# A recommendation tower's tail: early blocks' sums joined on VectorE, dense inputs stacked for rounded matmuls, the last block turned behind both

## The chip, the cores and the metric

The kernel runs on one core of one Trainium2 chip. TensorE (PE in the profile) multiplies matrices into PSUM, its weight loads are listed apart as PEld. VectorE (DVE), ScalarE (ACT) and GpSimd (POOL) do elementwise work, and SyncE (SP) issues transfers. Each engine runs its own instruction stream in order and meets the others at semaphores. The metric is the device time of one execution in microseconds (us), the median of several runs.

## The reference

512 examples each look up 32 embeddings of 32 numbers. Two layers of a compressed interaction network (CIN) follow: products of all pairs of fields are mixed with a filter and clipped at zero. Each layer's output is summed over the embedding dimension d, which gives 128 numbers per layer. These 256 numbers and 16 dense inputs go through a small top network.

```python
for W in filters:                       # filter_0, filter_1
    z = jnp.einsum('bhd,bmd->bhmd', x0, prev)
    b, h, m, d = z.shape
    z = z.reshape(b, h * m, d)
    cur = jax.nn.relu(jnp.einsum('bpd,pn->bnd', z, W[0]))
    prev = cur
    outs.append(cur)
z = jnp.sum(jnp.concatenate(outs, axis=1), axis=-1)
...
h = jnp.concatenate([z, dense_ctx], axis=1)        # 256 + 16
h = jnp.maximum(h @ W_top1 + b_top1, 0.0)          # 512, "H1"
h = jnp.maximum(h @ W_top2 + b_top2, 0.0)          # 256, "H2"
y = h @ W_top3
```

## The kernel before, in words

The 512 examples are four blocks of 128 (BLOCKS), the 32 embedding coordinates eight groups of four (TD), and one block with one group is a tile, so there are 32 tiles (NT), eight to a block (PER_BLOCK). Every engine runs the same loop over pairs of tiles, written out as 16 steps a tile; tables such as PRODUCT and LAYER1 say at which step of which tile each piece of the next tiles' layer 1 is issued. This order is fixed by hand.

At the start GpSimd gathers the rows of blocks 0 and 1, one indirect transfer for each field (line 294). While it does so SP loads the weights, ScalarE rounds the filter w2 to w2_hi (line 385) and VectorE forms w2_lo, what the rounding left (line 478). When block 0 is there, ScalarE stages the first tile (line 394).

Within a tile, layer 1 is five products on VectorE (line 488), each followed by a matmul on TensorE into the bank acc1 (line 631). Layer 2 is the mixing: 16 steps with two banks each and three matmuls a bank (lines 644 to 646), in fp32r, a rounded form of fp32, as hi times hi, hi times lo and lo times hi. TensorE also makes transposes for a later tile (line 622). The mixed banks are weighted and added by VectorE in even steps (line 525, into acc2_v), and in odd steps by ScalarE (line 436), whose terms GpSimd adds (lines 322, 328, 333, into acc2_p). At the end of each tile VectorE clips both and adds them to the block's totals sum2_v and sum2_p (line 241); each holds for a block ED = 2 tiles of 128x128, examples on partitions. The last tile's GpSimd work is done partly by VectorE (last_terms, lines 540 to 546).

The tail begins when TensorE has done its last mixing matmul. `turn(t)` adds a block's four tiles (two of sum2_v, two of sum2_p) and transposes them at once, by four fp32 matmuls with the identity into 128 columns of acc1 (line 670). Blocks 0 to 2 are turned first. Then comes the first half of H1 for its four groups of 128 outputs: the layer-1 sums by 128 rows of W_top1 (line 689), and the dense inputs by its last 16 rows (line 691). The last block is turned after that, ScalarE copies acc1 to sums[:, 1] (line 458), and the second half of H1 follows (line 696), then ScalarE's bias and clip (line 462), H2 (line 701) and the output (line 707). The banks of H1 are the oldest mixing banks, so the first half waits for the engines that still read them.

Of the kernel before, what the change touches and what calls it, by code (L numbers as in the profile page):

```python
# [30 lines left out]
F32 = mybir.dt.float32  # L31
F32R = mybir.dt.float32r
# [70 lines left out]
def tower(nc, a, tables, out):  # L103
    with ExitStack() as ctx:
# [19 lines left out]
        w2_lo = sb("w2_lo", [P, G, COLS], F32R)  # L124
        dense = sb("dense_sb", [DENSE, B])
        bias1 = sb("bias1", [P, H1 // P])
        bias2 = sb("bias2", [P, H2 // P])
        w_top1 = sb("w_top1_sb", [P, K1T, H1])
        w_top2 = sb("w_top2_sb", [P, H1 // P, H2])
# [16 lines left out]
        sum2_p = sb("sum2_p", [P, BLOCKS, ED, N2])  # L146

        sums = sb("sums", [P, 2, B])
        hid1 = sb("hid1", [P, H1 // P, B])
# [18 lines left out]
        s_w2_in = sem("s_w2_in")  # L168
        s_top_in = sem("s_top_in")
        s_gather = sem("s_gather")  # L170
        s_out = sem("s_out")
# [23 lines left out]
        s_sum2_p = sem("s_sum2_p")  # L195
        s_sums1 = sem("s_sums1")
        s_turned = sem("s_turned")
        s_sums2 = sem("s_sums2")
# [48 lines left out]
        def _(sp):  # L247
# [5 lines left out]
            sp.dma_start(w2[:], a["w2"]).then_inc(s_w2_in, 16)  # L253
            sp.dma_start(dense[:], a["dense"]).then_inc(s_top_in, 16)
            sp.dma_start(bias1[:], a["b_top1"]).then_inc(s_top_in, 16)
            sp.dma_start(bias2[:], a["b_top2"]).then_inc(s_top_in, 16)
            sp.dma_start(w_top3[:], a["w_top3"]).then_inc(s_top_in, 16)
            sp.dma_start(w_top1[:, 0:2], a["w_top1"][0:2 * P].rearrange("(k p) n -> p k n", p=P)
                         ).then_inc(s_top_in, 16)
            sp.dma_start(w_top1[0:DENSE, 2], a["w_top1"][2 * P:]).then_inc(s_top_in, 16)  # L260
            sp.dma_start(w_top2[:], a["w_top2"].rearrange("(k p) n -> p k n", p=P)).then_inc(
                s_top_in, 16)

            def shift(tile):
# [21 lines left out]

        TOP_IN = 7 * 16

# [92 lines left out]
        def _(act):  # L381

            act.wait_ge(s_w2_in, 16)
            for g in range(0, G, 2):
                nc.scalar.activation(w2_hi[:, g:g + 2], w2[:, g:g + 2], ACT.Copy).then_inc(
                    s_w2_hi, 1)

            def stage(tile, pair, p):
# [66 lines left out]


            act.wait_ge(s_turned, 1)
            nc.scalar.activation(sums[:, 1], acc1[:], ACT.Copy).then_inc(s_sums2, 1)
            act.wait_ge(s_top_in, TOP_IN)
# [10 lines left out]
        def _(dve):  # L470
            for total in (sum1, sum2_v, sum2_p):
                nc.vector.memset(total[:], 0.0).then_inc(s_zeroed, 1)
            nc.vector.memset(rolled[3 * F:, J - 1], 0.0).then_inc(s_zeroed, 1)
            dve.wait_ge(s_w1_in, 32)
            nc.vector.tensor_tensor(w1[:], w1[:], w1_back[:], ALU.add).then_inc(s_w1, 1)
            for n, g in enumerate(range(0, G, 2)):
# [3 lines left out]
                                            s_w2_lo, 1)  # L480
            dve.wait_ge(s_zeroed, 4)

# [67 lines left out]
            def sum_relu2_p(tile, pair, par):  # L550
# [4 lines left out]
                add_relu(nc.vector, sum2_p, acc2_p[:, par], pair).then_inc(s_sum2_p, 1)  # L555

            def pair_of_tiles(pair):
                for p in range(2):
                    tile = 2 * pair + p
                    for s in range(STEPS):  # L560
# [11 lines left out]
                        if live(tile) and s % WAYS == 0:  # L572
                            add_step(tile, p, s)
                        if isinstance(tile, int) and tile == NT - 1 and s == 1:

                            dve.wait_ge(s_sum1, NT)
                            nc.vector.tensor_reduce(
                                out=sums[:, 0].rearrange("p (t b) -> p t b", t=BLOCKS),
                                in_=sum1[:].rearrange("p t (d b) -> p t b d", d=TD), op=ALU.add,
                                axis=AXX).then_inc(s_sums1, 1)  # L580
# [9 lines left out]
        def _(pe):  # L590
# [72 lines left out]

            def turn(t):
                tiles = PER_BLOCK * (t + 1)
                pe.wait_ge(s_sum2_v, tiles)
                pe.wait_ge(s_sum2_p, tiles)
                for n, (part, c) in enumerate((part, c) for part in (sum2_v, sum2_p)
                                              for c in range(ED)):
                    last = nc.tensor.matmul(acc1[:, P * t:P * (t + 1)], part[:, t, c], ident[:],  # L670
                                            start=n == 0, stop=n == 2 * ED - 1)
                return last


            pe.wait_ge(s_sum1, NT)
            for t in range(BLOCKS - 1):
                turn(t)
            pe.wait_ge(s_top_in, TOP_IN)
            pe.wait_ge(s_sums1, 1)
            for m in range(H1 // P):  # L680
# [5 lines left out]
                if m == 3:  # L686
# [3 lines left out]
                                 stop=False)  # L690
                nc.tensor.matmul(banks_h1[m][:], w_top1[0:DENSE, 2, cut], dense[:], start=False,  # L691
                                 stop=False)
            turn(BLOCKS - 1).then_inc(s_turned, 1)
            pe.wait_ge(s_sums2, 1)
            for m in range(H1 // P):
                nc.tensor.matmul(banks_h1[m][:], w_top1[:, 1, m * P:(m + 1) * P], sums[:, 1],  # L696
                                 start=False, stop=True).then_inc(s_h1, 1)
# [67 lines left out]
```

## Time and profile before

| what | value |
|---|---|
| median of 3 runs | 983.12 us (982.19 to 985.49) |
| the profiled execution | 985.05 us, span of its instructions 983.2 us |
| busy TensorE / weight loads | 914.3 / 663.1 us |
| busy VectorE / ScalarE / GpSimd | 761.8 / 637.4 / 756.9 us |
| mean granted TensorE clock | 0.993 of full speed |

The span runs from the first to the last instruction of the profiled execution; its own time is 1.85 us longer. Times inside the span are counted from its start. A busy share is an average over the whole span, so it tells little of the last 30 us, which is where most of the edit lies. In the trace every fp32 matmul is two instructions and two weight loads, and an fp32r matmul is one of each. The ends of matmuls are modelled, so distances between starts are read rather than single durations.

### The profile page before, as it was taken

The page shows a single profiled execution, that of the slowest core. Times are in us where ns is not written, and L with a number is a line of the kernel's source. Part 1 is how long each engine was busy: PE and PEld are TensorE (multiplying, and loading weights), DVE is VectorE, ACT ScalarE, POOL GpSimd, SP SyncE. Part 2 cuts the span into 40 slices and gives each one's busy share as a digit, 9 for nine tenths or more (in the row PEclk, how much of TensorE's full clock was granted, in tenths as well). Part 3 has the DMA queues.
Part 4 walks back from the last instruction along what each step waited for, and adds up shares of the span by engine and source line. Part 5 has one row for each costly group of instructions (what it writes and reads, how often), then busy time and mean ns, then how long its engine had stood idle before and what let it go on. Part 6 is the DMA issues. An engine that isn't in the chain of part 4 may idle for free.

```text
span 983.2 us, 18069 instructions
## 1 busy us (share of the span) xinstructions
PE 914.3 (93%) x3596; PEld 663.1 (67%) x3596; DVE 761.8 (77%) x2350; ACT 637.4 (65%) x2188; POOL 756.9 (77%) x421
## 2 busy tenths in 40 slices
PE   0059999999999999999999999999999999999998
PEld 0027777777777777777677777777777767777763
DVE  3026988988888888888878888888988788888880
ACT  2006767676777767677677767677777767676761
POOL 6777877677788888988988888988876767677760
PEclk9999999999999999999999999999999999999998
DMA  5032111111111111212211111222111111111000
GB/s 173 12 96 55 40 42 45 52 51 51 53 45 41 42 41 46 54 53 53 53 50 40 40 42 43 53 53 53 51 51 37 39 34 42 51 51 51 1 1 0
DMA packets 34293, 46.20 MB, mean 47 GB/s; under 512 B 11329, under 2 KB 14145, under 8 KB 34146
## 3 DMA queue, kind: packets, MB, share of 16 engines
q1 hardware_dynamic: 30178, 43.89, 16.1%
q0 software_dynamic: 4096, 2.11, 1.4%
q8 instruction: 6, 0.10, 0.0%
q14 instruction: 13, 0.11, 0.0%
HBM read 6.10 MB, written 0.00 MB: 6 GB/s over the span
## 4 chain that ended last, share of the span: by engine, by line
PE 85%; DVE 6%; issue 3%; POOL 3%; SPq 1%; DMA 1%; DVEq 0%; ACT 0%; POOLq 0%
PE bank L644 22%; PE bank L646 22%; PE bank L645 22%; PE acc L631 14%; POOL rows L294 3%; DVE acc_v L525 3%; PE bank L622 2%; DVE z L488 1%; SPq L272 1%; PE bank L701 1%; PE bank L696 1%; DMA rolled<-x_rep 0%; PE acc L670 0%; PE bank L691 0%; DVE sum_v L241 0%
## 5 line engine op out<-in xcount | busy, mean ns | idle before, releaser
L322 POOL TENSOR_TENSOR acc_p<-acc_p,terms 128x1024 f32<-128x1024 f32 x223 | 550.4, 2468 | 154.2 <-ACT terms L436 151.2
L525 DVE SCALAR_TENSOR_TENSOR acc_v<-bank,scale,acc_v 128x128 f32<-128x128 f32 x1984 | 534.7, 340 | 134.0 <-PE bank L646 133.6
L436 ACT ACTIVATE terms<-bank,scale 128x128 f32<-128x128 f32 x1792 | 486.6, 382 | 204.5 <-PE bank L646 204.5
L644 PE MATMUL bank<-w_hi,cur_hi 128*128 128x512 f32 x1024 | 471.6, 461 | 2.9 <-DVE acc_v L525 2.8
L646 PE MATMUL bank<-w_hi,cur_lo 128*128 128x512 f32 x1024 | 406.8, 397 | 0.0
L645 PE MATMUL bank<-w_lo,cur_hi 128*128 128x512 f32 x1024 | 405.8, 396 | 0.0
L644 PEld LDWEIGHTS bank<-w_hi,cur_hi 128*128 128x128 f32 x1024 | 193.7, 189 | 86.4 <-DVE acc_v L525 38.7
L645 PEld LDWEIGHTS bank<-w_lo,cur_hi 128*128 128x128 f32 x1024 | 194.4, 190 | 76.1 <-issue 37.3
L646 PEld LDWEIGHTS bank<-w_hi,cur_lo 128*128 128x128 f32 x1024 | 193.7, 189 | 46.5
L631 PE MATMUL acc<-z,w 128*128 128x512 f32 x320 | 172.3, 621 | 16.1 <-DVE z L488 11.5
L488 DVE TENSOR_TENSOR z<-rolled,x_rep 128x512 f32<-128x512 f32 x160 | 138.4, 865 | 45.2 <-DMA rolled<-x_rep 43.2
L436 ACT ACTIVATE acc_p<-bank,scale 128x128 f32<-128x128 f32 x256 | 69.5, 382 | 58.5 <-PE bank L646 58.5
L631 PEld LDWEIGHTS acc<-z,w 128*128 128x128 f32 x320 | 56.1, 194 | 40.6 <-DVE z L488 25.0
L294 POOL DMA_INDIRECT rows<-in_tbl,ids_sb x64 | 63.3, 990 | 22.5 <-issue 17.2
L294 POOL DMA_INDIRECT next_rows<-in_tbl,next_ids x64 | 72.4, 1132 | 10.4 <-issue 4.7
L622 PE MATMUL bank<-ident_sb,staged 128*128 128x128 f32 x128 | 20.1, 282 | 46.9 <-ACT staged L394 46.9
L394 ACT ACTIVATE staged<-rows 128x512 f32 (+1 forms) x32 | 38.4, 1199 | 30.3 <-POOLq L354 29.2
L622 PEld LDWEIGHTS bank<-ident_sb,staged 128*128 128x128 f32 x128 | 16.5, 146 | 52.0 <-issue 48.0
L328 POOL TENSOR_TENSOR acc_p<-acc_p 128x512 f32<-128x512 f32 x31 | 44.6, 1438 | 3.3 <-DMA rows<-in_tbl,ids_sb 1.7
L409 ACT ACTIVATE x_rep<-bank 128x512 f32<-128x512 f32 x32 | 20.7, 645 | 16.0 <-PE bank L622 16.0
L333 POOL TENSOR_TENSOR acc_p<-acc_p 128x256 f32<-128x256 f32 x31 | 22.8, 735 | 3.6 <-POOL acc_p L328 2.3
L494 DVE SCALAR_TENSOR_TENSOR cur_lo<-acc,cur_hi 128x512 fp32r<-128x512 f32 x32 | 21.7, 678 | 4.5 <-ACT cur_hi L416 4.5
(42 smaller groups left out, 185.6 us busy)
## 6 DMA issues: line engine op xcount, KB each, us to landing
rolled<-x_rep SPq DMA_DIRECT2D x512, 64.0 KB, 2.0
rolled<-x_rep SPq DMA_DIRECT2D x32, 192.0 KB, 2.5
w<-in_w SPq DMA_DIRECT2D x1, 2048.0 KB, 10.0
rows<-in_tbl,ids_sb POOLq DMA_INDIRECT x64, 2.5
w_top_sb<-in_w_top SPq DMA_DIRECT2D x2, 512.0 KB, 8.1
next_rows<-in_tbl,next_ids POOLq DMA_INDIRECT x64, 2.5
w<-in_w_forth SPq DMA_DIRECT2D x1, 320.0 KB, 3.2
w_back<-in_w_back SPq DMA_DIRECT2D x1, 320.0 KB, 3.5
```

What stands on the lines that cost most here:

```text
L294: nc.gpsimd.indirect_dma_start(out=dest[:, f, :], out_offset=None, in_=tables[f], in_offset=bass.IndirectOffsetOnAxis(ap=of_ids[:, f:f + 1 ...
L322: nc.gpsimd.tensor_tensor(acc4_p[:, par], acc4_p[:, par], terms[:, place], ALU.add).then_inc(s_added_p, 1)
L328: nc.gpsimd.tensor_tensor(acc4_p[:, par, :, 0:2], acc4_p[:, par, :, 0:2], acc4_p[:, par, :, 2:4], ALU.add).then_inc(s_folded, 1)
L394: nc.scalar.activation(staged[:], src.to_broadcast([P, TD, Q, F]), ACT.Copy).then_inc(s_staged, 1)
L436: last = nc.scalar.activation(dest[:, c, hh], bank[:, N2 * hh:N2 * (hh + 1)], ACT.Copy, scale=scale[:, par, h, d:d + 1])
L488: nc.vector.tensor_tensor(z1[:, j], rolled[:, j], x_rep[:], ALU.mult).then_inc(s_z1, 1)
L525: nc.vector.scalar_tensor_tensor(out=total, in0=src, scalar=x_h, in1=total, op0=ALU.mult, op1=ALU.add).then_inc(s_added_v, 1)
L622: last = nc.tensor.transpose(x_t[:, P * d:P * (d + 1)], staged[:, d].rearrange("p q f -> p (q f)"), ident[:])
L631: nc.tensor.matmul(acc1[:], w1[:, j], z1[:, j], start=j == 0, stop=j == J - 1).then_inc(s_l1, 1)
L644: nc.tensor.matmul(bank[:], hi, w2_hi[:, g], start=True, stop=False)
L645: nc.tensor.matmul(bank[:], hi, w2_lo[:, g], start=False, stop=False)
L646: nc.tensor.matmul(bank[:], lo, w2_hi[:, g], start=False, stop=True).then_inc(s_mixed, 1)
```

## The change

- `add_blocks_done`: in step 1 of tile 30, VectorE adds sum2_p to sum2_v for blocks 0 to 2 (768 columns) and then the two halves of the result (384 columns) into done2. Each of these blocks is then turned by one matmul instead of four.
- The dense inputs are stacked three times on 96 partitions, at partitions 0, 32 and 64, with zeros between (two memsets ahead of the others, six loads behind a wait for them). ScalarE rounds the stack and its weights to fp32r, and VectorE replaces one part of each by what the rounding left: the parts of the inputs are hi, lo, hi, those of the weights hi, hi, lo. One fp32r matmul over 96 rows stands where one fp32 matmul over 16 rows stood.
- The copy of acc1 to sums[:, 1] is split: blocks 0 to 2 after their turn, block 3 after its own.
- The last block is still turned by four matmuls behind the first half of H1, and now also waits for the copy of the other blocks.

```diff
-        dense = sb("dense_sb", [DENSE, B])
+        dense = sb("dense_sb", [3 * F, B])
+        dense_f = sb("dense_f", [3 * F, B], F32R)
+        w_dense = sb("w_dense", [3 * F, H1])
+        w_dense_f = sb("w_dense_f", [3 * F, H1], F32R)
...
+        done2 = sb("done2", [P, BLOCKS - 1, N2])
...
-            sp.dma_start(dense[:], a["dense"]).then_inc(s_top_in, 16)
...
-            sp.dma_start(w_top1[0:DENSE, 2], a["w_top1"][2 * P:]).then_inc(s_top_in, 16)
...
+            sp.wait_ge(s_zeroed, 2)
+            for r in range(0, 3 * F, F):
+                sp.dma_start(dense[r:r + DENSE], a["dense"]).then_inc(s_dense_in, 16)
+                sp.dma_start(w_dense[r:r + DENSE], a["w_top1"][2 * P:]).then_inc(s_dense_in, 16)
...
+            act.wait_ge(s_dense_in, DENSE_IN)
+            nc.scalar.activation(dense_f[:], dense[:], ACT.Copy).then_inc(s_dense_hi, 1)
+            nc.scalar.activation(w_dense_f[:], w_dense[:], ACT.Copy).then_inc(s_dense_hi, 1)
...
+            last = P * (BLOCKS - 1)
             act.wait_ge(s_turned, 1)
-            nc.scalar.activation(sums[:, 1], acc1[:], ACT.Copy).then_inc(s_sums2, 1)
+            nc.scalar.activation(sums[:, 1, 0:last], acc1[:, 0:last], ACT.Copy).then_inc(
+                s_sums2, 1)
+            act.wait_ge(s_turned, 2)
+            nc.scalar.activation(sums[:, 1, last:], acc1[:, last:], ACT.Copy).then_inc(s_sums2, 1)
...
-            for total in (sum1, sum2_v, sum2_p):
-                nc.vector.memset(total[:], 0.0).then_inc(s_zeroed, 1)
+            for part in (dense, w_dense, sum1, sum2_v, sum2_p):
+                nc.vector.memset(part[:], 0.0).then_inc(s_zeroed, 1)
...
+            dve.wait_ge(s_dense_hi, 1)
+            nc.vector.tensor_tensor(dense_f[F:2 * F], dense[F:2 * F],
+                                    dense_f[F:2 * F].bitcast(F32), ALU.subtract).then_inc(
+                                        s_dense_f, 1)
+            dve.wait_ge(s_dense_hi, 2)
+            nc.vector.tensor_tensor(w_dense_f[2 * F:], w_dense[2 * F:],
+                                    w_dense_f[2 * F:].bitcast(F32), ALU.subtract).then_inc(
+                                        s_dense_f, 1)
...
+            def add_blocks_done():
+
+                n, tiles = BLOCKS - 1, PER_BLOCK * (BLOCKS - 1)
+                dve.wait_ge(s_sum2_v, tiles)
+                dve.wait_ge(s_sum2_p, tiles)
+                nc.vector.tensor_tensor(sum2_v[:, 0:n], sum2_v[:, 0:n], sum2_p[:, 0:n],
+                                        ALU.add).then_inc(s_done2, 1)
+                dve.wait_ge(s_done2, 1)
+                nc.vector.tensor_tensor(done2[:], sum2_v[:, 0:n, 0], sum2_v[:, 0:n, 1],
+                                        ALU.add).then_inc(s_done2, 1)
...
+                        if isinstance(tile, int) and tile == NT - 2 and s == 1:
+                            add_blocks_done()
...
             pe.wait_ge(s_sum1, NT)
+            pe.wait_ge(s_done2, 2)
             for t in range(BLOCKS - 1):
-                turn(t)
+                last = nc.tensor.matmul(acc1[:, P * t:P * (t + 1)], done2[:, t], ident[:],
+                                        start=True, stop=True)
+            last.then_inc(s_turned, 1)
+
             pe.wait_ge(s_top_in, TOP_IN)
+            pe.wait_ge(s_dense_f, 2)
             pe.wait_ge(s_sums1, 1)
...
-                nc.tensor.matmul(banks_h1[m][:], w_top1[0:DENSE, 2, cut], dense[:], start=False,
+                nc.tensor.matmul(banks_h1[m][:], w_dense_f[:, cut], dense_f[:], start=False,
                                  stop=False)
-            turn(BLOCKS - 1).then_inc(s_turned, 1)
+
+            t = BLOCKS - 1
+            pe.wait_ge(s_sum2_v, NT)
+            pe.wait_ge(s_sum2_p, NT)
             pe.wait_ge(s_sums2, 1)
+            parts = [part[:, t, c] for part in (sum2_v, sum2_p) for c in range(ED)]
+            for n, part in enumerate(parts):
+                last = nc.tensor.matmul(acc1[:, P * t:P * (t + 1)], part, ident[:], start=n == 0,
+                                        stop=n == len(parts) - 1)
+            last.then_inc(s_turned, 1)
+            pe.wait_ge(s_sums2, 2)
```

## Rows read from the trace of the kernel before

**Rows 1.** The page: the chain of work that ended last, shares of the span by engine.
```profile
PE 85%; DVE 6%; issue 3%; POOL 3%; SPq 1%; DMA 1%; DVEq 0%; ACT 0%; POOLq 0%
```

**Rows 2.** That chain in order of time, the tail: start us, us, what.
```profile
952.90 2.68 PE acc L670 x24
955.58 0.86 PE bank L689 x2
...
963.81 1.77 PE acc L670 x8
966.26 5.97 PE bank L696 x8
972.23 6.87 PE bank L701 x16
979.09 1.82 PE bank L707 x4
```

**Rows 3.** Busy time by windows: stretch, us, five engines, PEclk, DMA share, GB/s.
```profile
937.00:938.00 1.00, 0.11 (x1) 0.11 (x2) 1.00 (x5) 0.60 (x3) 1.00 (x1) 1.00 0.00 0
962.00:964.00 2.00, 2.00 (x6) 0.56 (x5) 0.00 (x0) 0.00 (x0) 0.00 (x0) 1.00 0.00 0
964.00:966.00 2.00, 1.57 (x8) 1.27 (x7) 0.00 (x0) 0.39 (x1) 0.00 (x0) 0.51 0.00 0
...
970.00:972.00 2.00, 2.00 (x5) 0.83 (x4) 0.00 (x0) 1.28 (x2) 0.00 (x0) 0.78 0.00 0
```

**Rows 4.** Timeline of the tail: start, us, instructions, and idle time before with its releaser.
```profile
954.52 1.23 DVE L540 TENSOR_TENSOR acc_p<-acc_p,terms 128x1024 f32<-128x1024 f32 x1
...
956.37 0.29 PEld L691 LDWEIGHTS bank<-dense_sb,w_top_sb 16*128 16x128 f32 x2 [0.76 <-issue]
...
956.97 0.42 DVE L241 SCALAR_TENSOR_TENSOR sum_p<-acc_p,sum_p 128x256 f32<-128x256 f32 x1
...
965.61 0.60 ACT L458 ACTIVATE sums<-acc 128x512 f32<-128x512 f32 x1 [11.12 <-PE acc L670]
```

**Rows 5.** The chain in order of time, one mixing matmul of tile 30.
```profile
898.14 0.24 PE bank L644
```

**Rows 6.** The page's costliest groups: line, operation, shapes, count | busy us, mean ns | idle before.
```profile
L436 ACT ACTIVATE terms<-bank,scale 128x128 f32<-128x128 f32 x1792 | 486.6, 382 | 204.5 <-PE bank L646 204.5
```

**Rows 7.** Timeline around the first steps of tile 30, on VectorE, GpSimd and TensorE.
```profile
906.21 0.70 DVE L488 TENSOR_TENSOR z<-rolled,x_rep 128x512 f32<-128x512 f32 x1
907.79 2.16 DVE L525 SCALAR_TENSOR_TENSOR acc_v<-bank,scale,acc_v 128x128 f32<-128x128 f32 x8 [0.88 <-PE bank L646]
...
906.44 1.62 POOL L328 TENSOR_TENSOR acc_p<-acc_p 128x512 f32<-128x512 f32 x1
908.14 0.74 POOL L333 TENSOR_TENSOR acc_p<-acc_p 128x256 f32<-128x256 f32 x1
...
908.99 1.02 PE L631 MATMUL acc<-z,w 128*128 128x512 f32 x2
```

**Rows 8.** Timeline around 848, two tiles earlier, on the same three engines.
```profile
847.80 2.67 DVE L488 TENSOR_TENSOR z<-rolled,x_rep 128x512 f32<-128x512 f32 x1
...
847.52 2.39 POOL L322 TENSOR_TENSOR acc_p<-acc_p,terms 128x1024 f32<-128x1024 f32 x1 [0.29 <-ACT terms L436]
...
850.51 1.13 PE L631 MATMUL acc<-z,w 128*128 128x512 f32 x2 [0.89 <-DVE z L488]
```

**Rows 9.** Timeline of the start, on VectorE, GpSimd and ScalarE.
```profile
13.75 4.63 DVE L478 TENSOR_TENSOR w_lo<-w,w_hi 128x1024 fp32r<-128x1024 f32 x4 [7.09 <-ACT w_hi L385]
14.24 1.55 POOL L294 DMA_INDIRECT rows<-in_tbl,ids_sb  x1 [0.30 <-issue]
16.09 1.97 POOL L294 DMA_INDIRECT rows<-in_tbl,ids_sb  x1 [0.31 <-issue]
18.37 0.94 POOL L294 DMA_INDIRECT rows<-in_tbl,ids_sb  x1 [0.30 <-issue]
...
45.71 1.07 ACT L394 ACTIVATE staged<-rows 128x512 f32<-128x512 f32 x1 [29.16 <-POOLq L354]
```

More of the change, by code:

```diff
@@ L124, in tower @@
         w2_lo = sb("w2_lo", [P, G, COLS], F32R)
-        dense = sb("dense_sb", [DENSE, B])
+        dense = sb("dense_sb", [3 * F, B])
+        dense_f = sb("dense_f", [3 * F, B], F32R)
+        w_dense = sb("w_dense", [3 * F, H1])
+        w_dense_f = sb("w_dense_f", [3 * F, H1], F32R)
         bias1 = sb("bias1", [P, H1 // P])
         bias2 = sb("bias2", [P, H2 // P])
-        w_top1 = sb("w_top1_sb", [P, K1T, H1])
+        w_top1 = sb("w_top1_sb", [P, 2, H1])
         w_top2 = sb("w_top2_sb", [P, H1 // P, H2])
@@ L169, in tower @@
         s_top_in = sem("s_top_in")
+        s_dense_in = sem("s_dense_in")
         s_gather = sem("s_gather")
@@ L196, in tower @@
         s_sums1 = sem("s_sums1")
+        s_dense_hi = sem("s_dense_hi")
+        s_dense_f = sem("s_dense_f")
+        s_done2 = sem("s_done2")
         s_turned = sem("s_turned")
@@ L257, in _ @@
             sp.dma_start(w_top3[:], a["w_top3"]).then_inc(s_top_in, 16)
-            sp.dma_start(w_top1[:, 0:2], a["w_top1"][0:2 * P].rearrange("(k p) n -> p k n", p=P)
+            sp.dma_start(w_top1[:], a["w_top1"][0:2 * P].rearrange("(k p) n -> p k n", p=P)
                          ).then_inc(s_top_in, 16)
-            sp.dma_start(w_top1[0:DENSE, 2], a["w_top1"][2 * P:]).then_inc(s_top_in, 16)
             sp.dma_start(w_top2[:], a["w_top2"].rearrange("(k p) n -> p k n", p=P)).then_inc(
                 s_top_in, 16)
+            sp.wait_ge(s_zeroed, 2)
+            for r in range(0, 3 * F, F):
+                sp.dma_start(dense[r:r + DENSE], a["dense"]).then_inc(s_dense_in, 16)
+                sp.dma_start(w_dense[r:r + DENSE], a["w_top1"][2 * P:]).then_inc(s_dense_in, 16)
             def shift(tile):
@@ L285, in _ @@
             sp.wait_ge(s_out, 16)
-        TOP_IN = 7 * 16
+        TOP_IN = 5 * 16
+        DENSE_IN = 6 * 16
         @block.gpsimd
@@ L480, in _ @@
                                             s_w2_lo, 1)
-            dve.wait_ge(s_zeroed, 4)
+            dve.wait_ge(s_dense_hi, 1)
[6 more added lines that the diff above has]
+                                        s_dense_f, 1)
+            dve.wait_ge(s_zeroed, 6)
             def product1(tile, j):
@@ L661, in _ @@
             over_pairs(pe, pair_of_tiles)
[L664 to L672, printed above, removed]
             pe.wait_ge(s_sum1, NT)
+            pe.wait_ge(s_done2, 2)
             for t in range(BLOCKS - 1):
-                turn(t)
+                last = nc.tensor.matmul(acc1[:, P * t:P * (t + 1)], done2[:, t], ident[:],
+                                        start=True, stop=True)
+            last.then_inc(s_turned, 1)
             pe.wait_ge(s_top_in, TOP_IN)
+            pe.wait_ge(s_dense_f, 2)
             pe.wait_ge(s_sums1, 1)
```

## The prediction

> **What bounds the kernel now.** I read the page first. In the chain of work that ended last, TensorE (PE) holds most of the span [rows 1]; an idle VectorE (DVE), ScalarE (ACT) or GpSimd (POOL) is therefore worth nothing by itself, and a change pays only where it shortens what PE runs, or what PE waits for. Then I read that chain in order of time from the last mixing matmul on [rows 2], because almost the whole edit lies there. The reader is to see that this tail is PE work without a break, but for one copy by ACT between 965.6 and 966.3: 24 instructions that turn blocks 0 to 2, sixteen for the first half of layer H1 (sums of CIN layer 1, and dense inputs), eight that turn block 3, eight for the second half of H1, then H2 and the output. An fp32 matmul is two instructions in this trace. Third, the windows with the granted clock [rows 3]: full speed, 2.4 GHz, until about 964 (the mean of 0.51 over the next 2 us is half nearly throughout), half, 1.2 GHz, until about 970.9 (a mean of 0.78 over 970 to 972), then full again. The timeline then gives the neighbours of that chain [rows 4]: where weight loads stop overlapping, when DVE has the last block's sums ready, and the ACT copy.
>
> **The three early blocks.** Before, the turn of blocks 0 to 2 is 24 instructions in 2.68 us, 0.112 us each [rows 2]. After, done2 is one 128x128 tile per block, so 3 fp32 matmuls, 6 instructions, 6 x 0.112 = 0.67 us. PE saves 2.01 us on the path.
>
> **The first half of H1.** It takes from 955.58 to 963.81, 8.23 us [rows 2]. Sixteen instructions at the 0.43 us of the H2 matmuls (6.87 us for 16) would be 6.88; the missing 1.35 us is the weight load at each change between 128-row and 16-row weights, which starts only when the matmul ahead has ended (the weight loader stood idle 0.76 us first, [rows 4]). After the change the dense part is one rounded (fp32r) matmul over 96 rows in place of two fp32 instructions over 16. The mixing matmuls are fp32r with the same 512 columns and take 0.24 us on the chain [rows 5]. So four times (0.86 + 0.24) = 4.40 us, a saving of 3.83. No row shows 96-row weights: the bounds are no exposed load (4.40) and all of them still exposed (4.40 + 1.35 = 5.75). I take 4.40, since 96 is nearer to the 128-row rows, which hide their loads even where fp32 and fp32r alternate. The Trainium skill, TensorEngine Tiling (Array Packing), section Tiling Modes, says that changing the row tiling drains the array; the layouts it lists have 32, 64 or 128 rows, so by it 96 rows stay in the undivided layout and the sum would be 4.40; the exposed loads around the 16-row weights agree with it.
>
> **The last block.** It keeps its four matmuls (eight instructions) and stays ahead of the second half of H1. They took 1.77 us, almost all at half clock; at the 0.112 us of the early turns they take 0.89, a saving of 0.88. They need DVE's last sum, which ends at 956.97 + 0.42 = 957.39 [rows 4]. PE would now arrive at 952.90 + 0.67 + 4.40 = 957.97. So this wait has 0.6 us to spare, and it is what is late next: of anything saved ahead of it beyond 0.6 us nothing would be left. The ACT copy of block 3 is 128 columns instead of 512. That copy took 0.60 us; ACT's scaled 128-column copies out of PSUM take 0.382 [rows 6]. Saving 0.22. The copy of blocks 0 to 2 is released by the first turn at about 953.5, behind ACT's last terms, and lies under the first half of H1; without that cover it would cost at most the old 0.60.
>
> **The second half of H1** is not edited, but its eight instructions took 5.97 us because the clock was at half [rows 2, 3]. At 0.43 each it is 3.44, a saving of 2.53. Whether it comes depends on the clock. The rows show that it fell while PE was in the stretch where half of its instructions were 16-row dense products and every pair stood behind an exposed load. It had stayed full through the 24 short turns and the long stretches of 128-row matmuls, also where PE all but paused in the last tile, busy 0.11 of the 1 us from 937 [rows 3]. After the change the 16-row work is gone and the only thin spots are two short turns and the ACT copy. I take full clock; the other end is 0.88 + 2.53 = 3.41 us back. H2 and the output already run at full clock.
>
> Gains: 2.01 + 3.83 + 0.88 + 0.22 + 2.53 = 9.47 us.
>
> **What is added in tile 30.** DVE gets two adds in step 1: 768 and 384 columns. From 1.23 us for 1024 columns [rows 4] and 0.70 for 512 [rows 7] a column costs 1.04 ns, so 0.96 and 0.56 us. They stand ahead of product 2 of tile 31, at 906.21, whose matmul starts at 908.99 [rows 7]; product 2 ends at 906.91, so 2.08 us are spare and 1.52 us of adds alone would cost nothing (the lower bound). But POOL adds at the same time, and the two exclude each other: at 847.80 the same product took 2.67 us because a POOL add that began 0.28 us before held it, and PE then stood idle 0.89 us [rows 8]; in [rows 7] it is POOL's add that is held. The second new add waits on a semaphore for the first, which lets POOL in between. POOL's 512-column add, once DVE was out of the way at 906.91, ran until 906.44 + 1.62 = 908.06, so 1.15 us. Then: first add until 907.17, POOL until 908.32, second add until 908.88, product 2 until about 909.55 (it overlaps its predecessor by some hundredths), PE 0.6 us late. If POOL's next add (0.74 us) also gets in, 1.34 late. I take 0.6, bounds 0 and 1.34. PE is the bound, so it does not come back; DVE's own lateness ends in the next steps, where it idles between its additions (0.88 us at 907.79 [rows 7]). The Trainium skill, GPSIMD Engine Reference, section Key points, names this contention too, for DVE instructions with two SBUF inputs, and the 2.67 us agree.
>
> **What is added at the start.** Two memsets, four more DMAs in total on SP's queue (two removed, six added, with a wait ahead of them), two ACT copies and two DVE subtractions. SP's first shift comes only after ACT's first staging, and ACT has nothing to do for 29.16 us until that staging at 45.71 [rows 9]; so the loads, their wait and the copies are hidden. Without that cover ACT's copies, 512 columns each as the one of [rows 4], would cost 2 x 0.60 us. The way the start can cost is POOL's gathers, which set it: while DVE ran four two-input subtractions for 4.63 us, two gathers took 1.55 and 1.97 us [rows 9] where the others take 0.94, together 1.64 longer, or 0.35 us for each us of DVE. The new subtractions are 2 x 0.70 = 1.4 us, so 0.5 us; bounds 0 (a gather need not meet them) and 1.4.
>
> **The sum.** 9.47 - 0.6 - 0.5 = 8.4 us. The profiled execution took 985.05 us (span 983.2 and 1.85 around it), which would become 976.7. The median of the runs is 983.12, so the forecast is 974.7.
>
> **Rivals.**
> - *The clock still falls in the tail*, at the last turn as before, and returns after as long. For it: a turn, then an ACT copy, precede the same matmuls. Against it: the thin dense products are gone. 3.41 us back: 978.1.
> - *The loads at the change of weights stay exposed*, 96 rows counting as another layout. +1.35: 976.1.
> - *The rounded dense product does not run as one pass* but as two instructions of 0.43: 4 x (0.86 - 0.24) = 2.48 more, 977.2. The mixing rows speak against it.
> - *PE's saving only turns into waiting for DVE.* If DVE's last sum ended x us later than 957.39, x - 0.6 would be lost; to be no change it would need 6 us or more, and nothing is added to DVE after tile 30. About 982.
> - *Slower: the clock falls at the last turn and does not come back before the end.* The turn, the second half of H1, H2 and the output are 0.89 + 3.44 + 6.87 + 1.82 = 13.0 us of PE work at full clock, which would double: 987.7. It decides from about 11.4 us of such work at half clock. Against it: before, the clock came back during the second half of H1.
>
> **How the numbers follow.** Chances: forecast 0.62, clock falls 0.14, loads exposed 0.13, two passes 0.04, waiting for DVE 0.04, clock stays down 0.03. The forecast's own bounds are 973.6 (neither added cost) and 976.3 (both at their upper ends, 0.74 + 0.9 more). The range must take in the fallen clock, 978.1, with half a microsecond for the spread of the runs, and a little under 973.6 likewise: 972.8 to 978.6, which leaves out the last two cases and mixtures, under 2 in 10. Against 983.12, 0.3% is 2.9 us, about what a measurement of this kernel can tell from no change: faster 0.93, same 0.04, slower 0.03.
>
> **What would show it.** Right: six turn instructions in about 0.7 us; H1's first half in about 4.4 us with no idle weight loads at the dense product; the last turn starting within a few tenths of DVE's last sum; the eight instructions of H1's second half at 0.43 us; the clock at full throughout. Product 2 of tile 31 with a pause of PE of about half a microsecond behind it; a gather or two lengthened around 17 to 20 us. Wrong: a clock row at half after 957; a dense product above 0.24 us or behind an exposed load; a wait of PE for the last sum; a PE pause over 1.4 us in tile 30; ACT's first staging more than 1.4 us later than 45.71.

## The result and the profile after

| kernel | median us | runs | ratio to before, 95% interval |
|---|---|---|---|
| before | 983.12 | 7 (982.19 to 988.12) | |
| changed | 978.32 | 7 (976.99 to 979.54) | 0.9936 [0.9914, 0.9959] |
| the same changed kernel, another comparison (e10) | 978.06 | 9 (977.03 to 979.71) | 0.9943 [0.9920, 0.9966] |

The change makes the kernel faster: the medians differ by 4.8 us, 0.49%. The ratio in the table, 0.64% under 1, is not that of the medians; the means of the seven runs, 984.57 and 978.32, differ by 6.25 us, because two runs before lie near 988. The forecast was 974.7, 8.4 less than before, in a range of 972.8 to 978.6. So the sign held and the time lies in the range, at its slow end: 57% of the forecast gain came, by the medians.

In the comparison of e10 the kernel before ran in 980.5 to 983.0 us eleven times (mean granted clock 0.991 to 1.000), in 985.06 once and in 987.0 to 988.2 eight times (0.988 to 0.990). The profiled execution of before (985.05 us, clock 0.993) is one in which the clock fell in the tail [rows 3]; the runs at the median were not profiled.

The changed kernel's chain in order of time, from the first half of H1 on (start us, us, what):

```profile
957.04 0.86 PE bank L723 x2
...
961.43 0.91 PE acc L734 x8
962.69 3.70 PE bank L739 x8
966.39 6.87 PE bank L744 x16
973.26 1.82 PE bank L750 x4
```

Against [rows 2]: from the end of the last mixing matmul to the end of the span it was 983.2 - 952.90 = 30.3 us, and is 977.3 - (957.04 - 0.67) = 20.9 us, 9.4 us less. H1's first half takes 961.43 - 957.04 = 4.39 us where it took 8.23, the last turn 0.91 where it took 1.77, H1's second half 3.70 where it took 5.97. The clock stays at full speed through all of it (busy time by windows, columns as in [rows 3], PEclk ahead of the last two numbers):

```profile
960.00:962.00 2.00, 2.00 (x12) 1.43 (x11) 0.83 (x2) 0.00 (x0) 0.00 (x0) 1.00 0.04 8
962.00:964.00 2.00, 1.63 (x6) 0.81 (x6) 0.00 (x0) 0.36 (x2) 0.00 (x0) 1.00 0.00 0
964.00:966.00 2.00, 2.00 (x6) 0.95 (x5) 0.00 (x0) 1.72 (x3) 0.00 (x0) 1.00 0.00 0
```

The timeline of the same stretch, against [rows 4]:

```profile
956.21 0.83 PE L707 MATMUL acc<-ident_sb,done 128*128 128x128 f32 x6
957.31 0.19 PEld L725 LDWEIGHTS bank<-dense_f,w_dense_f 96*128 96x128 f32 x1 [0.24 <-issue]
960.44 0.42 DVE L249 SCALAR_TENSOR_TENSOR sum_p<-acc_p,sum_p 128x256 f32<-128x256 f32 x1
961.27 0.61 PE L734 MATMUL acc<-ident_sb,sum_v 128*128 128x128 f32 x4
962.36 0.28 ACT L477 ACTIVATE sums<-acc 128x128 f32<-128x128 f32 x1 [4.01 <-PE acc L734]
```

Six turn instructions start at 956.21, and the next product 0.67 us behind them. The weight loader stood idle 0.24 us before the load of the 96-row product, as inside any pair, where it had stood idle 0.76 us before the 16-row load. The last turn starts at 961.27, 0.41 us behind DVE's last sum (960.44 + 0.42), so PE does not wait for it. The tail did what the prediction said.

What was lost lies in tile 30. The timeline on DVE and POOL, and the list of PE's waits from 895 us on (engine, line, whom it waited for: total us, times, longest):

```profile
905.22 0.61 DVE L547 TENSOR_SCALAR acc_v<-bank,scale 128x128 f32<-128x128 f32 x2
...
907.29 0.97 DVE L589 TENSOR_TENSOR sum_v<-sum_v,sum_p 128x768 f32<-128x768 f32 x1
908.30 1.53 DVE L592 TENSOR_TENSOR done<-sum_v 128x384 f32<-128x384 f32 x1
909.75 1.22 DVE L515 TENSOR_TENSOR z<-rolled,x_rep 128x512 f32<-128x512 f32 x1
...
912.97 1.90 DVE L515 TENSOR_TENSOR z<-rolled,x_rep 128x512 f32<-128x512 f32 x1
...
916.86 2.72 DVE L515 TENSOR_TENSOR z<-rolled,x_rep 128x512 f32<-128x512 f32 x1
...
907.52 1.89 POOL L340 TENSOR_TENSOR acc_p<-acc_p 128x512 f32<-128x512 f32 x1
909.49 0.93 POOL L345 TENSOR_TENSOR acc_p<-acc_p 128x256 f32<-128x256 f32 x1
911.91 2.40 POOL L334 TENSOR_TENSOR acc_p<-acc_p,terms 128x1024 f32<-128x1024 f32 x1 [1.49 <-ACT terms L451]
916.63 2.40 POOL L334 TENSOR_TENSOR acc_p<-acc_p,terms 128x1024 f32<-128x1024 f32 x1 [2.32 <-ACT terms L451]
```
```profile
PE acc L671 <- DVE z L515: 1.6, 2, 0.8
PE bank L684 <- DVE acc_v L552: 1.5, 1, 1.5
```

Of these two waits only the first is new. The second lies in tile 31 and was 1.6 us before. PE in the timeline, where it waited for products 2 and 4:

```profile
911.03 1.12 PE L671 MATMUL acc<-z,w 128*128 128x512 f32 x2 [0.78 <-DVE z L515]
...
919.63 1.12 PE L671 MATMUL acc<-z,w 128*128 128x512 f32 x2 [0.77 <-DVE z L515]
```

Product 2 ran from 906.21 to 906.91 before [rows 7]. Now the second add (0.56 us of work) takes 1.53 because POOL's 512-column add got in ahead of it, product 2 takes 1.22 because POOL's 256-column add got in ahead of that, and products 3 and 4 take 1.90 and 2.72 us: each now starts 1.06 and 0.23 us after one of POOL's big adds has begun, and ends 0.56 and 0.55 us after that add. PE's matmuls of products 1 to 4 stood 3.66 us apart before (905.33, 908.99, 912.65, 916.31) and now start at 906.41, 911.03, 914.92 and 919.63: 0.96 us lost at product 2, 0.23 at product 3, 1.05 at product 4. From DVE's first addition of tile 30 to that of tile 31 it is 933.52 - 905.22 = 28.30 us; before it was 930.05 - 904.13 = 25.92. That is 2.38 us lost in all.

At the start, the first staging came at 47.30 instead of 45.71 [rows 9], 1.59 us later:

```profile
6.91 0.83 DVE L494 TENSOR_TENSOR w<-w,w_back 128x640 f32<-128x640 f32 x1
6.96 1.59 POOL L306 DMA_INDIRECT rows<-in_tbl,ids_sb  x1 [0.30 <-issue]
...
13.85 1.98 POOL L306 DMA_INDIRECT rows<-in_tbl,ids_sb  x1 [0.30 <-issue]
16.14 1.97 POOL L306 DMA_INDIRECT rows<-in_tbl,ids_sb  x1 [0.31 <-issue]
18.41 1.20 POOL L306 DMA_INDIRECT rows<-in_tbl,ids_sb  x1 [0.30 <-issue]
...
47.30 1.07 ACT L409 ACTIVATE staged<-rows 128x512 f32<-128x512 f32 x1 [29.42 <-POOLq L366]
```

Four gathers are long instead of two. The one at 6.96 starts 0.05 us behind DVE's addition for w1, which the two new memsets moved back by 1.1 us; the one at 18.41 meets the new subtractions. The rest of the 1.59 us is the first gather, 0.23 us later, and the longer collision at 13.85.

### The profile page after: what moved, and what is told of

Its sections match the earlier page's. It is cut to its first block, busy times and chain, and to the rows that moved or that the text cites. A ratio compares the mean times of both kernels' runs of the same rounds, so it can differ in the third digit from the quotient of the medians.

```text
span 977.3 us, 18038 instructions
## 1 busy us (share of the span) xinstructions
PE 903.6 (92%) x3574; PEld 657.5 (67%) x3574; DVE 770.2 (79%) x2356; ACT 640.6 (66%) x2191; POOL 758.5 (78%) x421
## 4 chain that ended last, share of the span: by engine, by line
PE 82%; DVE 8%; issue 4%; POOL 3%; SPq 1%; DMA 1%; DVEq 0%; ACT 0%; POOLq 0%
PE bank L684 22%; PE bank L686 22%; PE bank L685 22%; PE acc L671 14%; DVE acc_v L552 4%; POOL rows L306 3%; DVE z L515 2%; PE bank L662 2%; SPq L283 1%; PE bank L744 1%; DVE sum_v L249 0%; DVE sum L249 0%; DMA rolled<-x_rep 0%; DVE sums L617 0%; PE bank L739 0%
## 5 line engine op out<-in xcount | busy, mean ns | idle before, releaser
L515 DVE TENSOR_TENSOR z<-rolled,x_rep 128x512 f32<-128x512 f32 x160 | 142.1, 889 | 47.2 <-DMA rolled<-x_rep 45.3
L249 DVE SCALAR_TENSOR_TENSOR sum_v<-acc_v,sum_v 128x256 f32 (+1 forms) x32 | 25.3, 791 | 0.0
```

The lines of the kernel that those rows point to most:

```text
L515: nc.vector.tensor_tensor(z1[:, j], rolled[:, j], x_rep[:], ALU.mult).then_inc(s_z1, 1)
```

## The experiments

All times are medians. Each kernel ran beside the kernel before on the same chip, and the ratio to it, with its interval, stands in brackets. Where a run is set against the changed kernel, that is 978.32 us unless it says otherwise.

**Adds in another place, e1.**

```diff
-                        if isinstance(tile, int) and tile == NT - 2 and s == 1:
+                        if isinstance(tile, int) and tile == NT - 2 and s == 7:
                             add_blocks_done()
```

> The two adds of the early blocks stand in step 7 of tile 30, behind the last product of layer 1, instead of step 1. Theory 1 (the adds hurt because they make the products of tile 31 late, and late products then fall behind GpSimd's adds): the three long products (1.22, 1.90 and 2.72 us) are back at 0.7, and from the first addition of tile 30 to that of tile 31 it is again about 25.9 us instead of 28.3; up to 0.5 us may be lost to banks that come free late, as the adds themselves can wait some 2 us for GpSimd; 1.9 to 2.4 us faster than the changed kernel. Theory 2 (any 1.5 us of VectorE work in this tile costs the same, because VectorE sets the pace there): tile 30 stays near 28 us, no change.

Measured: 980.96 us (0.9972 [0.9956, 0.9988]), 2.6 slower than the changed kernel; tile 30 takes 936.49 - 904.92 = 31.6 us. Both theories missed. The products are back at 0.7 us, as theory 1 wanted, but the adds and the sums behind them took the place of the products. DVE in the timeline, and PE's waits from 880 us on:

```profile
918.97 2.78 DVE L592 TENSOR_TENSOR done<-sum_v 128x384 f32<-128x384 f32 x1
...
923.81 1.45 DVE L249 SCALAR_TENSOR_TENSOR sum_p<-acc_p,sum_p 128x256 f32<-128x256 f32 x1
...
927.26 2.36 DVE L249 SCALAR_TENSOR_TENSOR sum_v<-acc_v,sum_v 128x256 f32<-128x256 f32 x1
```
```profile
PE bank L684 <- DVE acc_v L552: 4.9, 4, 1.9
```

What is held is a DVE instruction with two SBUF inputs that starts inside a POOL add. The sums need 0.42 us; here one started 0.32 us behind an add and took 2.36. DVE then gave its banks back late, and PE waited for them. Not every overlap does this: in the trace of before, and again in that of the changed kernel, eight products started 0.05 to 0.07 us behind a POOL add, took 0.67 or 0.68 us, and it was the add that took 2.97 to 3.00 us instead of 2.4. The second add above, which waits for the first, started 0.03 us behind a POOL add (918.94) and was held all the same; what decides such close cases stays open. So the cause is neither the products alone nor the amount of DVE work, but where in POOL's rhythm a two-input instruction falls.

**One add instead of two, e4.**

```diff
-                dve.wait_ge(s_done2, 1)
-                nc.vector.tensor_tensor(done2[:], sum2_v[:, 0:n, 0], sum2_v[:, 0:n, 1],
-                                        ALU.add).then_inc(s_done2, 1)
...
-                last = nc.tensor.matmul(acc1[:, P * t:P * (t + 1)], done2[:, t], ident[:],
-                                        start=True, stop=True)
+                for c in range(ED):
+                    last = nc.tensor.matmul(acc1[:, P * t:P * (t + 1)], sum2_v[:, t, c], ident[:],
+                                            start=c == 0, stop=c == ED - 1)
```

> Only the first add (768 columns) stays in step 1 of tile 30; each early block is turned by two matmuls instead of one, 0.67 us more in the tail. Theory 1 (the wait of the second add for the first lets GpSimd in, and what follows is late): product 2 ends near 908.9 by the clock of the changed kernel instead of 910.97, no product falls behind GpSimd, tile 30 costs at most 0.4 us over the 25.9 of before; 1.3 to 1.7 us faster than the changed kernel. Theory 2 (already the first add puts VectorE out of step with GpSimd): the products are still 1.2 to 2.7 us long, tile 30 stays over 27 us; slower by the 0.67 us of the tail.

Measured: 976.72 us (0.9921 [0.9896, 0.9946]), 1.6 faster than the changed kernel, in spite of 1.34 us of turns where the changed kernel has 0.67. Tile 30 takes 930.36 - 904.37 = 25.99 us, 0.07 more than before. Its DVE:

```profile
906.44 0.96 DVE L589 TENSOR_TENSOR sum_v<-sum_v,sum_p 128x768 f32<-128x768 f32 x1
907.33 1.78 DVE L515 TENSOR_TENSOR z<-rolled,x_rep 128x512 f32<-128x512 f32 x1
...
911.10 0.68 DVE L515 TENSOR_TENSOR z<-rolled,x_rep 128x512 f32<-128x512 f32 x1
```

POOL gets in once (1.78 us), the lateness stays within the spare 2 us, and the next product is in step again. Theory 1 holds in its outcome, but not in its reason: product 2 does not wait for the add, and starts as the add ends (907.33 against 906.44 + 0.96), yet it was held. So POOL gets in without a wait of one DVE instruction for the other.

**The second add on GpSimd, e6.** VectorE's second add is left out, and each block is turned by one matmul again.

```diff
+                    if isinstance(tile, int) and tile == NT - 1 and s == 4:
+                        n = BLOCKS - 1
+                        pool.wait_ge(s_done2, 1)
+                        nc.gpsimd.tensor_tensor(done2[:], sum2_v[:, 0:n, 0], sum2_v[:, 0:n, 1],
+                                                ALU.add).then_inc(s_done2, 1)
```

> As the run with one add on VectorE in step 1 of tile 30, but GpSimd makes the second add in tile 31, where it waits 1.8 us for ScalarE, so each early block is turned once. If the second add costs only by its collision with GpSimd, tile 30 takes 26.0 us again and the tail loses the 0.67 us of the extra turns: 0.5 to 0.7 us faster than with one add, 976.1. If any early add costs, no gain.

Measured: 976.12 us (0.9925 [0.9897, 0.9952]), 0.6 under e4, as expected, though the runs of the two overlap. Tile 30: 931.29 - 905.28 = 26.01 us.

**A quiet start, e2.** The memsets of the stack behind the addition for w1, its subtractions behind the first x_rep.

```diff
-            for part in (dense, w_dense, sum1, sum2_v, sum2_p):
+            for total in (sum1, sum2_v, sum2_p):
...
+            for part in (dense, w_dense):
+                nc.vector.memset(part[:], 0.0).then_inc(s_zeroed, 1)
...
+            dve.wait_ge(s_x_rep, 1)
             dve.wait_ge(s_dense_hi, 1)
```

> The two memsets of the dense stack come after the addition for w1, so the older memsets and that addition stand where they stood; the loads wait for them; the two subtractions wait until x_rep of the first tile is there, when no gather of block 0 is left. Theory 1 (gathers are lengthened because VectorE's two-input work moved onto them): staging of the first tile from 47.30 back to 45.7 to 45.9; gathers around the addition for w1 0.94 each. Theory 2 (the longer transfer list, or the first load of the ids, delays the gathers): 47 stays. Of the 1.6 us at the start about 0.8 had come back by 129 us in the changed kernel, where the clock rose earlier, so the whole time may fall by 0.8 to 1.6 us only.

Measured: 976.86 us (0.9940 [0.9916, 0.9965]), 1.5 under the changed kernel. Staging at 45.85. This alone does not settle how much was chance, since e3 and e4, with the changed kernel's own start, staged at 45.75 and 45.91. Nor do the gathers account for all of the 1.5 us. The profile of e2 begins tile 30 at 902.22, 1.93 us before that of e10 below, but staged only 0.31 earlier; the rest is there by DVE's first addition of all (73.64 against 75.63), and between 60 and 65 us the granted clock was 1.00 in e2 and 0.68 in e10. Outside the span e2 takes 0.4 us less.

**The changed kernel again, e10.**

> The changed kernel once more, on the chip of its neighbours, to see how much of its start is chance: five profiles of kernels with the same start code staged the first tile between 45.70 and 46.50, this kernel's own profile at 47.30, where a gather met the addition for w1. If that was chance: staging at 45.7 to 46.5, gathers near 7 us at 0.94. If it belongs to this kernel: 47 again. Tile 30 should take 28.3 us again in either case.

Measured: 978.06 us, profiled at 978.45 (span 976.2). Staging in the timeline:

```profile
46.16 1.07 ACT L409 ACTIVATE staged<-rows 128x512 f32<-128x512 f32 x1 [26.99 <-POOLq L366]
```

The gather beside the addition for w1 was not held here: it started 0.03 us ahead of the addition (6.92) instead of 0.05 behind it.

```profile
6.89 0.94 POOL L306 DMA_INDIRECT rows<-in_tbl,ids_sb  x1 [0.30 <-issue]
```

Seven profiles of kernels with this start (e1, e3 to e6, e9 and this one) staged between 45.40 and 46.50, 45.96 on average; in all of them this gather started at 6.73 to 6.93, at most 0.02 us behind the addition, and took 0.94 us. So 47.30 was an unlucky meeting by some hundredths of a microsecond; in these seven the gather that meets the new subtractions is lengthened by 0.06 to 0.46 us. Tile 30 is not chance: the second add and the three products took 1.53, 1.21, 1.90 and 2.71 us again, and the tile 932.44 - 904.15 = 28.29.

**All subtractions off the gathers, e7**, on top of e6 and the memsets of e2: three of the four for w2 behind the first x_rep, the fourth and the dense ones between the first products, and PE waits for them only ahead of its first mixing matmul.

```diff
+            dve.wait_ge(s_x_rep, 1)
+            for n in range(3):
+                round_w2(n)
...
                                 product1(u, j)
+                                if isinstance(u, int) and u == 0 and j == 0:
+                                    round_w2(3)
+                                if isinstance(u, int) and u == 0 and j == 1:
+                                    round_dense()
```

> As the last, and in addition the memsets of the stack come after the addition for w1, and all of VectorE's subtractions (w2 and the dense stack) wait until x_rep of the first tile is there, when no gather of block 0 is left. Theory 1 (two-input work on VectorE lengthens the gathers that set the start): no gather over 1 us before the staging, which begins 1.6 us earlier than the 45.7 to 45.9 of the runs with undisturbed w1, at 44.1 to 44.3; the time falls by up to 1.6 us, to 974.5. Theory 2 (the gathers are long there because of the filter's own transfer): they stay long, no change. A loss would show as a first product later than 6.9 us after the staging.

Measured: 974.06 us (0.9906 [0.9877, 0.9935]). Every gather before the staging but the first takes 0.94 to 0.96 us, and the timeline has

```profile
44.11 1.07 ACT L414 ACTIVATE staged<-rows 128x512 f32<-128x512 f32 x1 [24.78 <-POOLq L371]
...
47.14 3.50 DVE L506 TENSOR_TENSOR w_lo<-w,w_hi 128x1024 fp32r<-128x1024 f32 x3 [39.18 <-ACT x_rep L429]
...
51.03 0.69 DVE L530 TENSOR_TENSOR z<-rolled,x_rep 128x512 f32<-128x512 f32 x1 [0.40 <-DMA rolled<-x_rep]
```

The first product is still released by its transfer, 6.92 us behind the staging. So DVE's two-input work lengthens the gathers, and that cost was in the kernel before too. The median is 2.06 us under e6, more than the 1.6 expected; the profile of e6 had staged at 46.31, 2.2 us later than this one.

**The sum of layer 1 in pieces, e8**, and e11, the same kernel again.

```diff
-                        if isinstance(tile, int) and tile == NT - 1 and s == 1:
-
+                        if isinstance(tile, int) and tile == NT - 1 and s in (1, 3, 5, 7):
+                            t = s // 2
                             dve.wait_ge(s_sum1, NT)
                             nc.vector.tensor_reduce(
-                                out=sums[:, 0].rearrange("p (t b) -> p t b", t=BLOCKS),
-                                in_=sum1[:].rearrange("p t (d b) -> p t b d", d=TD), op=ALU.add,
+                                out=sums[:, 0, P * t:P * (t + 1)],
+                                in_=sum1[:, t].rearrange("p (d b) -> p b d", d=TD), op=ALU.add,
```

> As the last, with the sum of layer 1 over d in tile 31, one VectorE instruction of 3.9 us behind which TensorE waited 1.5 us, cut into four of a block each in steps 1, 3, 5 and 7. It has one SBUF input. If the length of the lump makes TensorE wait, the pause of 1.5 us in tile 31 goes and the time falls by about 1.5 us, to 973. If the sum of VectorE's work in the tile decides, the pause stays.

> The fastest version (one add on VectorE, the second on GpSimd, subtractions and memsets off the gathers, the sum of layer 1 in four pieces) beside the changed kernel: 972.4 again, 5.5 to 6 us under the changed kernel, staging at 44.1 to 44.2, no pause of TensorE in tiles 30 and 31.

Measured: 972.44 us (0.9888 [0.9849, 0.9926]) and 972.12 (0.9876 [0.9841, 0.9910], 5 runs, 971.74 to 972.25). The second stands beside e10, 5.9 us under it and, by the medians, 1.1% under the kernel before. The wait below is from PE's list of e7, in tile 31; neither e8 nor e11 has one in tiles 30 and 31, though the four pieces of 1.08 us are together longer than the 3.89 us of the one.

```profile
PE bank L701 <- DVE acc_v L567: 1.5, 1, 1.5
```

**The old dense product, e3.** What brings the clock down?

```diff
-                nc.tensor.matmul(banks_h1[m][:], w_dense_f[:, cut], dense_f[:], start=False,
+                nc.tensor.matmul(banks_h1[m][:], w_dense[0:DENSE, cut], dense[0:DENSE], start=False,
```

> The changed kernel, but the dense inputs go through the two fp32 instructions over 16 rows as before; the stack is still built and not used. Theory 1 (the 16-row products expose weight loads and bring the clock down): the first half of H1 takes 8.2 us again with weight loads 0.76 us idle, the clock falls near the last turn, the second half of H1 takes about 6 us; 3.8 to 7.3 us slower than the changed kernel. Theory 2 (the 24 short turns brought the clock down): 8.2 us for the first half, but the clock stays and the second half of H1 takes 3.7 us; 3.8 us slower.

Measured: 982.20 us (1.0005 [0.9981, 1.0028]): three of its ten runs at 987 to 989 with a mean clock of 0.990, the others between 980.4 and 982.9. The profile is of one of the three. Its chain, and a window:

```profile
960.20 1.70 PE bank L723 x2
...
967.90 2.02 PE acc L734 x8
970.27 5.60 PE bank L739 x8
```
```profile
960.00:962.00 2.00, 2.00 (x4) 0.47 (x4) 0.00 (x1) 0.00 (x0) 0.00 (x0) 0.62 0.03 8
962.00:964.00 2.00, 2.00 (x3) 0.50 (x4) 0.00 (x0) 0.00 (x0) 0.00 (x0) 0.50 0.00 0
```

The clock goes to half inside H1's first half, and pairs of 0.86 and 1.05 us become 1.70 and 2.00. The 24 short turns are gone here, so they were not needed for it. The first half takes 11.7 us, not 8.2, because the clock fell earlier than expected.

**96 rows without rounding, e5.** One copy of the inputs, zeros in the other 80 rows, two fp32 instructions.

```diff
-                nc.tensor.matmul(banks_h1[m][:], w_dense_f[:, cut], dense_f[:], start=False,
+                nc.tensor.matmul(banks_h1[m][:], w_dense[:, cut], dense[:], start=False,
```

> The changed kernel, but the dense product is two fp32 instructions over the 96 rows (inputs in the first 16, zeros in the rest; one pair of loads instead of three; the rounded stack is built and not used). It tells the row count from the rounding. Theory 1 (the number of rows exposes the loads): no exposed load, H1's first half 4 x (0.86 + 0.86) = 6.9 us, 2.5 more than in the changed kernel, and the clock stays. Theory 2 (going between two fp32 products with different inputs exposes them, whatever the rows): 8.2 us. For the clock, Theory 1a (a stretch with few rows in use brings it down): 80 zero rows are as little work as 16 rows, so it falls in some runs and single runs reach 985 and more; Theory 1b (the exposed loads, in which PE rests, bring it down): it stays full and the runs lie within 3 us.

Measured: 980.87 us (0.9974 [0.9952, 0.9995]), 2.6 over the changed kernel; ten runs from 978.72 to 981.54, clock 0.995 to 0.997 in all of them. Its chain reads 0.86 us for every pair of the first half, 6.88 in all, and no load is exposed:

```profile
956.28 0.86 PE bank L723 x2
957.14 0.86 PE bank L725 x2
958.00 0.86 PE bank L723 x2
```

So the exposed loads came from the 16 rows, not from fp32; the rounding saves another 2.5 us. And with 80 rows of zeros the clock did not fall: it is at 1.00 through the profiled tail; the other nine runs, at the mean clocks above, were not profiled.

**16 rows, grouped, e9.** The four 16-row products behind the four others.

```diff
+            for m in range(H1 // P):
+                cut = slice(m * P, (m + 1) * P)
+                nc.tensor.matmul(banks_h1[m][:], w_dense[0:DENSE, cut], dense[0:DENSE], start=False,
+                                 stop=False)
```

> The changed kernel with the fp32 dense products over 16 rows, but all four of them behind the four products of the layer-1 sums, so the rows change twice instead of eight times. H1's first half: 16 x 0.43 + 2 x 0.17 = 7.2 us instead of 8.2. What brings the clock down: Theory 1a (few rows in use): 3.4 us of 16-row work stand together, so the clock falls in the tail in at least as many runs as with the two kinds in turn (3 of 10 runs at 987 and more). Theory 1b (the rests at the exposed loads): two rests are left, the clock stays full, and the runs lie within 3 us, near 978.3 + 2.8 = 981.1.

Measured: 982.98 us (0.9982 [0.9961, 1.0002]), runs from 981.66 to 984.67 at clocks of 0.991 to 0.997. Chain and windows:

```profile
954.06 3.44 PE bank L723 x8
957.49 3.62 PE bank L727 x8
961.12 2.02 PE acc L736 x8
963.49 5.86 PE bank L741 x8
```
```profile
958.00:960.00 2.00, 2.00 (x6) 0.88 (x5) 0.00 (x0) 0.00 (x0) 0.00 (x0) 1.00 0.04 8
960.00:962.00 2.00, 2.00 (x7) 1.14 (x6) 0.00 (x0) 0.00 (x0) 0.00 (x0) 0.76 0.00 0
```

H1's first half takes 7.06 us with two exposed loads, at 957.4 and 961.05, and the clock still falls, at about 961.0, as the stretch of 16-row products ends. So a rest at every pair was not needed, and theory 1b as it was stated misses; the two rests that are left are not excluded as a part of the cause. What the falls of before, e3 and e9 have in common, and e5 has not, are the 16-row products. In how many of the 12 runs it fell is not shown, as only one was profiled; the median is 4.9 over e10, 2.2 more than the 2.67 us by which H1's first half is longer at full clock.

## Why the prediction was right, and where it missed

- *The early turns, H1's first half, the last turn, the copy, H1's second half*: forecast 9.47 us, measured 9.4 in both profiles of the changed kernel, against the one profile of before. The step that was chosen without a row, no exposed load with 96 rows, held, and e5 shows that it is the row count. The Trainium skill, TensorEngine Tiling (Array Packing), section Tiling Modes, says a change of the row tiling drains the array; e3, e5 and e9 agree, with loads exposed at each change to and from 16 rows and none at 96. The copy took 0.28 us, not 0.38; the second half 3.70, not 3.44; these two misses partly cancel.
- *Tile 30*: the step that failed. The prediction took 0.6 us, bounds 0 and 1.34, and said that "DVE's own lateness ends in the next steps, where it idles between its additions". It was 2.4 us. Both of POOL's short adds got in, as in the upper bound, and cost 0.96 us at product 2, inside the bounds. Then the lateness did not run off: DVE was moved out of step with POOL, the next two products each fell behind an add of 2.4 us, and 1.28 us more were lost there. The idle time I counted as a buffer was also what had kept these products clear of POOL: before, product 4 ran from 913.53 to 914.21, between two big adds, one until 913.21 and the next from 914.49. The mechanism was named, its repetition was not. e4 shows it from the other side: 1 us of adds cost 0.07 us, 1.5 us cost 2.4. The Trainium skill, GPSIMD Engine Reference, section Key points, names contention between GpSimd and VectorE instructions with two SBUF inputs; the held products, adds, sums and gathers here all agree with it.
- *The start*: taken as 0.5 us. In the one profile after it was 1.59, beyond the bound of 1.4; over seven profiles with the same start it is 0.25 on average against the one of before, 45.96 to 45.71. What is lost there does not all reach the end: in e10 DVE begins tile 30 at 904.15, against 904.13 before, though its staging was 0.45 us later. The 0.5 taken from the collisions with w2's subtractions lies just above the 0.06 to 0.46 us measured; that the memsets move the addition for w1, which can then start just ahead of a gather, was not in the working.
- *From the profile to the median*: the gain was counted in an execution of 985.05 us and taken from a median of 983.12. But 3.41 us of it were the fallen clock of that execution. Between it and the median lie 1.9 us, the likely share of the forecast that was counted but not to be had: seven of the twenty runs of before beside e10 had a mean clock of 0.997 or more, where the profiled execution, with this fall, had 0.993. They were not profiled, so this is argued, not shown. Between the means of the runs, which take in the falls, the gain is 6.25 us.
- *Outside the span* the changed kernel takes 2.2 us, the kernel before 1.85. It stays open: e2, e8 and e11 are back at 1.8 to 2.0, but e7, with e8's start, is at 2.2.

Together, with the profile of e10, whose start is the usual one: span 983.2 - 9.4 + 2.4 = 976.2, as measured; 0.4 us outside; 985.05 - 978.45 = 6.6 us from profile to profile. Of the forecast 8.4, 1.8 went in tile 30, and between the remaining 6.6 and the measured 4.8 lie the 1.9 between profile and median. That the start's 0.5 did not come and 0.4 came outside the span instead is chance.

That the time lies in the range is in part luck. The forecast's own bounds were 973.6 to 976.3, and 978.32 lies beyond them; the range reached to 978.6 for a fallen clock that did not happen, and what filled it were tile 30 and the step from the profile to the median. The rivals of the tail (clock, exposed loads, two passes, waiting for DVE) did not happen.

## What to carry to other kernels

Where two engines exclude each other for whole instructions, extra work is priced by where it falls in the other's rhythm and not by its length alone: follow the lateness through the next few instructions of both, not only to the first. A gain that hangs on the clock of one profiled execution has to be checked against the clock of the timed runs before it is taken from their median. Few-row matmuls in a tail cost twice: their weight loads are exposed, and the full clock may go for what follows.

## What the runs showed of the hardware that was not expected

- A POOL add held a DVE instruction with two SBUF inputs that started 0.32 us behind it until it was done: 0.42 us of work took 2.36 (e1). Products that started 0.05 to 0.07 us behind one took 0.68, and the add 3.0 instead of 2.4 (before). Two such DVE instructions in a row, where the second does not wait for the first, let POOL in as well (e4, 1.78 us for 0.68).
- Four subtractions on DVE lengthened two gathers on POOL from 0.94 to 1.55 and 1.97 us (before); with them moved away the first staging came at 44.11 instead of 45.71 (e7).
- In the profiles the granted clock fell to 1.2 GHz behind fp32 matmuls over 16 rows, whether other matmuls stood between them (before, e3) or not (e9), with PE busy throughout (2.00 of each 2 us from 956 to 964 before). With the same inputs over 96 rows of which 80 are zero it stayed at 2.4 GHz (e5).
